# The inverse root of the query and key norm on VectorE, and other steps and places for the norms

## The diff under test

ScalarE's square root goes away. VectorE gets a new stage `dve_root`: from the bits of the mean square it makes a first value of the inverse root, improves it in three rounds of three instructions, and folds in the epsilon; `dve_scale` keeps only the multiplication of the 1024 columns. The chain's semaphore counts 16 links instead of 8. In the first layer `cos`, `turn`, `v`, `add`, `scale`, `kturn`, `qturn` and `proj` get other steps. In every step, in both layers, VectorE's norms (`norm`, `normx`, `norm3`) now stand ahead of the maxima of the scores, and GpSimd's roots for them ahead of the masks and residuals.

```diff
@@ -43,6 +43,9 @@
 NVA = 4
 CLEARED = 5 + 2 * NVA + 2
 SCALES = 5
+ROUNDS = 3
+LINKS = 3 * ROUNDS + 7
+ROOT_BITS = float(0x5f3759df)
 
 
 def weight_group(e):
@@ -70,9 +73,9 @@
 BANKS_UNTIL = 8 * B - 4
 FIRST, LAST = -35, 8 * JOBS + 15
 AT = (
-    dict(stat=-21, norm=-20, tokens=-19, kq0=-18, kq1=-17, cos=-17, turn=-16, sums=-16, v=-15, add=-15, root=-15,
-         scale=-14, kturn=-13, qturn=-12, column=-11, vb=-3, kcb=-2, maxima=-2, mx=-1, ec=2,
-         out0=10, out1=11, on=12, proj=13),
+    dict(stat=-21, norm=-20, tokens=-19, kq0=-18, kq1=-17, cos=-16, turn=-15, sums=-16, v=-12, add=-14, root=-15,
+         scale=-13, kturn=-12, qturn=-11, column=-11, vb=-3, kcb=-2, maxima=-2, mx=-1, ec=2,
+         out0=10, out1=11, on=12, proj=16),
     dict(statx=-22, normx=-21, stat=-21, norm=-20, affine=-19, pre=-17, tokens=-16, kp=-15, qp=-13, v=-12, bias=-11,
          column=-11, qcb=-10, ck=-9, cq=-7, m3c=-6, vb=-3, kcb=-2, maxima=-2, mx=-1, ec=2,
          out0=10, out1=11, otc=11, on=12, proj=13, res=14, stat3=15, norm3=16, affine3=17, gateT=21, gate=22),
@@ -436,7 +439,7 @@
         b_full = [sem(f"b_full{n}") for n in range(3)]; b_done = [sem(f"b_done{n}") for n in range(3)]
         stats = sem("stats"); mvs = sem("mvs"); roots = sem("roots"); normed = sem("normed")
         statsx = sem("statsx"); mvsx = sem("mvsx"); rootsx = sem("rootsx"); normedx = sem("normedx"); affined = sem("affined")
-        ckm = sem("ckm"); scales = sem("scales"); rope = sem("rope"); chain = sem("chain"); sqrts = sem("sqrts")
+        ckm = sem("ckm"); scales = sem("scales"); rope = sem("rope"); chain = sem("chain")
         col0 = sem("col0"); classed = sem("classed"); qcb = sem("qcb"); kcb = sem("kcb"); vb = sem("vb"); biased = sem("biased")
         s_ps = sem("s_ps"); s_max = sem("s_max"); ms = sem("ms"); mc = sem("mc")
         t_ps = sem("t_ps"); exps = sem("exps"); masked = sem("masked")
@@ -709,7 +712,7 @@
 
             ps = spot(kind, n)
             after(pe, *given(kind, n))
-            pe.wait_ge(chain, 8 * CHAIN[n] + 8)
+            pe.wait_ge(chain, LINKS * CHAIN[n] + LINKS)
             o = 0 if kind == "kturn" else C
             for blk in range(2):
                 if is_class(n):
@@ -1068,15 +1071,9 @@
             ps = spot(f"kq{j}", n)
             if j == 0:
                 after(act, rope, 4 * n - 1)
-                after(act, chain, 8 * CHAIN[n] - 7)
+                after(act, chain, LINKS * (CHAIN[n] - 1) + 1)
             act.activation(qk[:, j, :], ps[:, :], ACT.Copy)
             act.activation(sq[:, j, :], ps[:, :], ACT.Square).then_inc(b_done[USE[f"kq{j}", n][0]], 1)
-
-        def act_root(act, n):
-
-            act.wait_ge(chain, 8 * CHAIN[n] + 2)
-            v = (slice(0, B), slice(0, HEADS)) if is_class(n) else (slice(0, P), slice(0, 64))
-            act.activation(root0[v], msq[v], ACT.Sqrt).then_inc(sqrts, 1)
 
         def act_turn(act, n, kind):
 
@@ -1214,8 +1211,6 @@
                     act_maxima(act, n)
                 for n, g in pv_group(s):
                     act_out(act, n, g)
-                for n in who(s, "root"):
-                    act_root(act, n)
 
         def act_expert_tile(act, m, n):
 
@@ -1336,27 +1331,36 @@
         def dve_sums(dve, n):
 
             v, squares, x, o = chain_of(n)
-            k = 8 * CHAIN[n]
+            k = LINKS * CHAIN[n]
             dve.wait_ge(*taken("k" if is_class(n) else "kq1", n))
             dve.tensor_reduce(ss[v], squares.rearrange("p (h d) -> p h d", d=D), AX, ALU.add).then_inc(chain, 1)
             dve.wait_ge(chain, k + 1)
             dve.tensor_scalar(msq[v], ss[v], 1.0 / D, 1e-30, ALU.mult, ALU.max).then_inc(chain, 1)
 
+        def dve_root(dve, n):
+
+            v, squares, x, o = chain_of(n)
+            k = LINKS * CHAIN[n]
+            dve.wait_ge(chain, k + 2)
+            dve.tensor_scalar(root0[v].bitcast(I32), msq[v].bitcast(I32), -0.5, ROOT_BITS, ALU.mult, ALU.add).then_inc(chain, 1)
+            for m in range(ROUNDS):
+                dve.wait_ge(chain, k + 3 * m + 3)
+                dve.scalar_tensor_tensor(tmp[v], root0[v], -0.5, root0[v], ALU.mult, ALU.mult).then_inc(chain, 1)
+                dve.wait_ge(chain, k + 3 * m + 4)
+                dve.tensor_tensor(tmp[v], tmp[v], msq[v], ALU.mult).then_inc(chain, 1)
+                dve.wait_ge(chain, k + 3 * m + 5)
+                dve.scalar_tensor_tensor(root0[v], tmp[v], 1.5, root0[v], ALU.add, ALU.mult).then_inc(chain, 1)
+            dve.wait_ge(chain, k + LINKS - 4)
+            dve.tensor_scalar(tmp[v], root0[v], 1e-6, 1.0, ALU.mult, ALU.add).then_inc(chain, 1)
+            dve.wait_ge(chain, k + LINKS - 3)
+            dve.reciprocal(tmp[v], tmp[v]).then_inc(chain, 1)
+            dve.wait_ge(chain, k + LINKS - 2)
+            dve.tensor_tensor(ss[v], root0[v], tmp[v], ALU.mult).then_inc(chain, 1)
+
         def dve_scale(dve, n):
 
             v, squares, x, o = chain_of(n)
-            k = 8 * CHAIN[n]
-            dve.wait_ge(sqrts, CHAIN[n] + 1)
-            dve.reciprocal(tmp[v], root0[v]).then_inc(chain, 1)
-            dve.wait_ge(chain, k + 3)
-            dve.tensor_tensor(tmp[v], tmp[v], msq[v], ALU.mult).then_inc(chain, 1)
-            dve.wait_ge(chain, k + 4)
-            dve.tensor_tensor(tmp[v], tmp[v], root0[v], ALU.add).then_inc(chain, 1)
-            dve.wait_ge(chain, k + 5)
-            dve.tensor_scalar(tmp[v], tmp[v], 0.5, 1e-6, ALU.mult, ALU.add).then_inc(chain, 1)
-            dve.wait_ge(chain, k + 6)
-            dve.reciprocal(ss[v], tmp[v]).then_inc(chain, 1)
-            dve.wait_ge(chain, k + 7)
+            dve.wait_ge(chain, LINKS * CHAIN[n] + LINKS - 1)
             if not is_class(n):
                 dve.wait_ge(rope, 4 * n + 4)
             by_head = lambda t: t.rearrange("p (h d) -> p h d", d=D)
@@ -1499,6 +1503,12 @@
                     dve_class_key_scores(dve, n)
                 for n in who(s, "gate"):
                     dve_gate(dve, n)
+                for n in who(s, "normx"):
+                    dve_norm_x(dve, n)
+                for n in who(s, "norm"):
+                    dve_norm(dve, n)
+                for n in who(s, "norm3"):
+                    dve_second_out(dve, n)
                 dve_max(dve, s)
                 for n in who(s, "proj"):
                     dve_add(dve, n)
@@ -1508,22 +1518,18 @@
                     dve_class_query_max(dve, n)
                 for n in who(s, "maxima"):
                     dve_maxima(dve, n)
-                for n in who(s, "normx"):
-                    dve_norm_x(dve, n)
-                for n in who(s, "norm"):
-                    dve_norm(dve, n)
                 for n in who(s, "statx"):
                     dve_stat_x(dve, n)
                 for n in who(s, "stat"):
                     dve_stat(dve, n)
-                for n in who(s, "norm3"):
-                    dve_second_out(dve, n)
                 for n in who(s, "stat3"):
                     dve_second(dve, n)
                 for n in who(s, "scale"):
                     dve_scale(dve, n)
                 for n in who(s, "sums"):
                     dve_sums(dve, n)
+                for n in who(s, "root"):
+                    dve_root(dve, n)
                 if s == CLASS_AT[0]["norm"]:
                     dve_scales(dve)
                     dve_clear(dve)
@@ -1651,7 +1657,7 @@
 
             pool.wait_ge(*taken("kq1", n))
             if n:
-                pool.wait_ge(chain, 8 * CHAIN[n - 1] + 8)
+                pool.wait_ge(chain, LINKS * CHAIN[n - 1] + LINKS)
             settle(pool)
             pool.tensor_tensor(by_head(ya), by_head(qk), rope_table("cos", 0, D), ALU.mult).then_inc(rope, 1)
 
@@ -1799,15 +1805,15 @@
             pool.memset(half[:, :], -0.5).then_inc(h_one, 1)
             pool.wait_ge(h_one, 6)
             for s in range(FIRST, LAST):
-                pool_mask(pool, s - 1)
-                for n in who(s, "res"):
-                    pool_residual(pool, n)
                 for n in who(s, "normx"):
                     root(pool, NORMX[n], ve2, mv2, rstd2, mvsx, rootsx)
                 for n in who(s, "norm"):
                     root(pool, NORM[n], ve, mv, rstd, mvs, roots)
                 for n in who(s, "norm3"):
                     root(pool, SECOND[n], ve3, mv3, rstd3, r_mv, r_rstd)
+                pool_mask(pool, s - 1)
+                for n in who(s, "res"):
+                    pool_residual(pool, n)
                 for n in who(s, "add"):
                     pool_turned(pool, n)
                 for n in who(s, "cos"):
```

## The program it belongs to

```python
def _layernorm(x):
    return (x - mean(x)) / sqrt(var(x) + 1e-5)

def _rms_norm(x, w, eps=1e-6):
    d = x.shape[-1]
    rms = jnp.linalg.norm(x, axis=-1, keepdims=True) * d ** (-0.5)
    return w * (x / (rms + eps))

def _L0_attn_ref(x, W_kqv, W_proj, q_norm_w, k_norm_w):      # x = layernorm(h)
    k, q, v = jnp.split(x @ W_kqv.T, 3, axis=2)              # 16 heads of 16
    ...
    q = q * cos + _rotate_half(q) * sin
    k = k * cos + _rotate_half(k) * sin
    q = _rms_norm(q, q_norm_w)
    k = _rms_norm(k, k_norm_w)
    scores = jnp.einsum('bhtd,bhsd->bhts', q, k) / jnp.sqrt(jnp.float32(D))
    scores = jnp.where(causal[None, None], -jnp.inf, scores)
    att = jax.nn.softmax(scores, axis=-1)
    y = jnp.einsum('bhts,bhsd->bhtd', att, v)
    return y.transpose(0, 2, 1, 3).reshape(B, T, C) @ W_proj.T
```

## Baseline

| | |
|---|---|
| median of 3 executions | 968.14 us (968.01 to 971.96) |
| profiled execution: its time, its span | 974.39 us, 972.4 us |
| TensorE matmuls busy | 748.7 us (77%) |
| TensorE weight loads busy | 549.0 us (56%) |
| VectorE busy | 490.8 us (50%) |
| ScalarE busy | 325.7 us (33%) |
| GpSimd busy | 358.5 us (37%) |
| chain that ended last, by engine | PE 62%, DVE 19%, DMA 8%, issue 6%, ACT 3%, POOL 2% |

### Profiler output for the unedited kernel

One profiled execution on the slowest core, in us unless ns is written; L12 is line 12 of the kernel. 1 busy time (PEld: TensorE's weight loads), 2 busy tenths in 40 slices (PEclk: granted clock), 3 DMA queues, 4 the chain that ended last, 5 costly groups with the idle time before them and its releaser, 6 DMA issues.

```text
span 972.4 us, 19125 instructions
## 1 busy us (share of the span) xinstructions
PE 748.7 (77%) x7124; PEld 549.0 (56%) x7125; DVE 490.8 (50%) x1547; ACT 325.7 (33%) x509; POOL 358.5 (37%) x469
## 2 busy tenths in 40 slices
PE   0046476788689788898888999988885299999996
PEld 0046143455455556665565666665543298888885
DVE  8993435654754565655346445435213443343332
ACT  0001131554554454343434434433331132223220
POOL 6682150442653444552333542422213112222221
PEclk9999985897899799999999999999896599999998
DMA  3017510000000000000000000000006931111110
GB/s 107 0 34 198 193 52 0 1 1 1 2 1 2 1 2 1 2 1 1 2 1 23 1 23 23 1 23 23 23 23 216 345 117 43 57 49 44 38 48 1
DMA packets 31780, 42.00 MB, mean 43 GB/s; under 512 B 14003, under 2 KB 22732, under 8 KB 31440
## 3 DMA queue, kind: packets, MB, share of 16 engines
q1 hardware_dynamic: 25456, 29.03, 9.2%
q0 software_dynamic: 3072, 8.42, 3.0%
q10 hardware_dynamic: 3168, 3.41, 1.2%
HBM read 31.90 MB, written 9.99 MB: 43 GB/s over the span
## 4 chain that ended last, share of the span: by engine, by line
PE 62%; DVE 19%; DMA 8%; issue 6%; ACT 3%; POOL 2%; ACTq 0%; DVEq 0%; POOLq 0%
PE psT L791 9%; PE psB L822 7%; PE psT L979 5%; PE psB L993 5%; PE psB L795 5%; DMA rows<-x_rows,idx 4%; PE psB L816 4%; PE psT L682 3%; PE psB L704 3%; DMA out<-rows 3%; PE psB L873 3%; DVE SJ L1374 2%; PE psB L692 2%; PE psB L742 2%; DVE NM L1378 2%
## 5 line engine op out<-in xcount | busy, mean ns | idle before, releaser
L791 PE MATMUL psT<-QF,KM 32*128 32x257 f32 (+2 forms) x1024 | 154.5, 392 | 23.6 <-ACT PT L1140 9.3
L795 PE MATMUL psB<-KM,QF 32*128 32x256 f32 (+2 forms) x1024 | 150.0, 414 | 7.3 <-DVE NM L1374 6.5
L1378 DVE TENSOR_REDUCE NM<-psB 128x2 f32<-128x512 f32 x128 | 82.5, 687 | 112.7 <-PE psB L795 112.7
L1374 DVE CUSTOM_DVE_ANT_0 SJ<-psB,tableb 128x129 bf16<-128x129 f32 (+1 forms) x256 | 76.4, 356 | 101.7 <-PE psB L795 101.5
L791 PEld LDWEIGHTS psT<-QF,KM 32*128 32x128 f32 x1024 | 81.8, 194 | 63.1 <-issue 36.7
L795 PEld LDWEIGHTS psB<-KM,QF 32*128 32x128 f32 x1024 | 88.3, 200 | 13.9 <-DVE NM L1374 10.6
L1142 ACT ACTIVATE PT<-psT 128x1028 f32<-128x1028 f32 x64 | 65.8, 1028 | 87.9 <-PE psT L802 78.2
L979 PE MATMUL psT<-xT,rows 128*128 128x128 f32 x768 | 93.3, 282 | 0.0
L979 PEld LDWEIGHTS psT<-xT,rows 128*128 128x128 f32 x768 | 90.3, 197 | 0.9
L1610 DVE TENSOR_SCALAR rows<-psT,b1t 128x128 f32<-128x128 f32 x192 | 54.1, 345 | 68.2 <-PE psT L979 68.2
L993 PE MATMUL psB<-w,rows 128*128 x384 | 86.7, 380 | 0.0
(11 more groups left out here) (326 smaller groups left out, 1428.9 us busy)
## 6 DMA issues: line engine op xcount, KB each, us to landing
w<-in_w SPq DMA_DIRECT2D x8, 1024.0 KB, 13.4
w1a<-in_w SPq DMA_DIRECT2D x8, 512.0 KB, 7.0
w1b<-in_w SPq DMA_DIRECT2D x8, 512.0 KB, 13.9
x_rows<-rows SPq DMA_DIRECT2D x7, 513.0 KB, 4.0
x_lane<-xs_sb ACTq DMA_DIRECT2D x32, 64.0 KB, 2.4
rows<-x_lane SPq DMA_DIRECT2D x28, 64.0 KB, 2.5
wqkv<-in_wqkv SPq DMA_DIRECT2D x2, 768.0 KB, 6.5
x_rows<-rows ACTq DMA_DIRECT2D x2, 513.0 KB, 10.5
```

Source lines behind the costliest of these rows:

```text
L791: pe.matmul(score_t_ps(n, h, i), key_of(n, h, slice(1 + i * P, 1 + (i + 1) * P)), query_of(n, h, slice(q0, T)), start=True, stop=False, sk ...
L795: mm = pe.matmul(score_ps(m, h, i), query_of(m, h, slice(1 + i * P, 1 + (i + 1) * P)), key_of(m, h, slice(0, 1 + (i + 1) * P) if layer_of( ...
L1374: e = dve.tensor_tensor_reduce(SJ[:, h % 2, j, 0:1 + (j + 1) * P], score_ps(n, h, j), tabb("mask")[:, P * (1 - j):T], 1.0, NEG, ALU.add, A ...
L1378: e = dve.tensor_reduce(NM[n % 2][:, :, c:c + 1], bank(5 + h % 2)[:, :].rearrange("p (j q) -> p j q", j=2), AX, ALU.max)
```

## Measured

New time over old: 1.0092, so slower.

| | before | after |
|---|---|---|
| median | 968.6 us (968.01 to 971.96) | 979.51 us (978.7 to 980.84) |
| profiled execution: its time, its span | 974.39 us, 972.4 us | 978.76 us, 976.7 us |
| VectorE busy | 490.8 us | 515.6 us |
| ScalarE busy | 325.7 us | 304.3 us |

The change makes the kernel slower: the ratio to the kernel before is 1.0092, 95% interval 1.0063 to 1.0121, about 9 us more. (The median before is 968.6 us here and not 968.14, as a fourth execution ran beside the change.) The forecast was 940 us.

What follows compares the result with a forecast made beforehand. TensorE was taken to set the first layer's pace, busy 81%, its idle time being what could be won. Of 43 us of waits two thirds, 28 us, would stay: 968 less 28 is 940 us, range 922 to 960 us.

Steps and rivals of the forecast that it cites:

- The gain: First layer: TensorE's waits for exponentials, scaled queries and keys, and normed tokens go, 30.8 us read, 43 us over seven pairs.
- two thirds of it stays: First layer: of the 43 us of TensorE waits removed, 28 us were expected to remain as gain.
- the room for the new instructions: VectorE, first layer: eight more short steps, 1.8 us a pair, 13 us over seven, fit into its idle 39%.
- the sum: Whole kernel: 968 us less 28 us of TensorE's first-layer idle time is 940 us.
- a short step at 0.23 us: VectorE's root, first layer: each of eight added steps a pair was taken as about 0.23 us.
- The rival: Both layers: norms waiting for GpSimd's root, and first-layer root rounds, delay maxima; 2 us in 16 pairs, about 978 us; slower 0.07.
- The second layer: It keeps its places but for the norms, so its effect on the time was counted as zero.

## Looking back

### Why the prediction was wrong

**The main cause.** The inverse root on VectorE, in one block of thirteen instructions, makes the kernel slower. With the square root put back on ScalarE alone, and the new steps and the new order of the norms kept, the ratio to the kernel before was 0.9876 instead of 1.0092: the root on VectorE costs 2.2%, about 21 us. The norms ahead of the maxima give 1.7%, about 16 us: alone they made a ratio of 0.9834, and with their order alone undone in the change the ratio rose from 1.0092 to 1.0265. What the new steps are worth stays open. The ratio is 0.9834 for the norms alone and 0.9876 for norms and new steps, a loss of 0.4% that is within their intervals (0.9759 to 0.991 and 0.9806 to 0.9945); but in the two profiled executions the stretch from the class tokens' projection to the last exponential of the second layer was 17 us longer with the new steps. A loss of 2.2%, a gain of 1.7% and a loss of 0.4% make the measured 0.9%; as each was read against the next, that sum is no proof of them.

**The gain was foreseen rightly, and in the stretch that I had read all of it came.** I had read that TensorE waits 30.8 us between 176 and 360 us for the exponentials behind the table loads, for the scaled queries and keys and for the normed tokens, and that the change takes these waits away. In the trace after the change none of them is left in that stretch. Over the whole first layer I had set them at 43 us; from 100 to 420 us they went from 40.9 to 11.7 us.

**The step that failed was "two thirds of it stays".** 29.8 us came back as another wait, that for the maxima of the scores, so of the 30.8 us nothing stayed, where I had allowed for a loss of one third. I had taken the room for the new instructions from VectorE's busy share: 39% idle, and 1.8 us more a pair. But the chain stands in VectorE's list as one block behind the maxima of one step and ahead of those of the next: in one pair it ran from 247.85 to 254.06 us, and only at 254.62 us came the next maxima. TensorE had other work for the first 1.2 us of it and then waited 6.83 us for the score banks. What counted was the block's length at that place: 3.6 us undisturbed, 3.9 to 6.5 us in the six pairs of that stretch, with waits of 1.8 to 6.8 us behind it, 28.1 us in all. Two runs show that place and length are the cause. With two of three rounds left out, 1.56 us less in each chain, the kernel took 13 us less (ratio 0.9955). With all instructions kept but spread over three steps it took 16 to 17 us less (ratio 0.9922), so the amount of work on VectorE was not what cost.

**What the sum left out.** I had counted only TensorE's idle time. From the first to the last exponential of the first layer (busy PE, PEld, DVE, ACT, POOL, and TensorE's mean clock third from the end) the kernel before, the change, the change with the square root back on ScalarE, and the kernel before with the norms ahead alone took:

```profile
174.50:438.10 263.60, 221.90 (x2252) 151.61 (x2252) 155.19 (x643) 126.11 (x209) 124.46 (x167) 0.90 0.01 2
175.60:442.30 266.70, 221.32 (x2244) 150.30 (x2244) 174.31 (x689) 107.76 (x191) 127.73 (x168) 0.88 0.01 2
171.90:425.00 253.10, 218.07 (x2244) 147.56 (x2244) 155.81 (x641) 125.38 (x209) 126.51 (x168) 0.92 0.01 2
171.20:416.20 245.00, 211.65 (x2252) 145.75 (x2252) 152.63 (x642) 125.67 (x208) 123.19 (x168) 0.94 0.01 2
```

Putting the square root back took 13.6 us off this stretch, 10.4 of them idle time of TensorE. The norms alone took 18.6 us off it; only 8.3 of them were idle time, and 10.3 came from the same 2252 matmuls taking less time at a mean clock of 0.94 instead of 0.90. That trace is of one of that kernel's two faster executions (946.75 us), so the size is rough, and no run separates the clock from the waits.

**The durations were taken from a quiet place.** I priced a short step at 0.23 us, which is right as a median. But in five of the six pairs between 176 and 362 us one instruction of the chain waited for GpSimd's addition of the rotated halves, and in the sixth the mean square just ahead of the chain did. The three lines of a round show it in their last figure (min, median, max in ns):

```profile
L1348 DVE SCALAR_TENSOR_TENSOR tmp<-root x27: 161/225/2311, 105.0 to 358.7; 128x64 f32<-128x64 f32 x24, 8x16 f32<-8x16 f32 x3
L1350 DVE TENSOR_TENSOR tmp<-tmp,msq x27: 161/225/2297, 105.2 to 358.9; 128x64 f32<-128x64 f32 x24, 8x16 f32<-8x16 f32 x3
L1352 DVE SCALAR_TENSOR_TENSOR root<-tmp,root x27: 161/226/2274, 105.4 to 359.2; 128x64 f32<-128x64 f32 x24, 8x16 f32<-8x16 f32 x3
```

With that addition cut from 1024 to 64 columns, which leaves out most of the rotation's sine part, the chains of the same six pairs took 3.6 to 4.4 us, and the kernel 9 us less (ratio 0.9997). This too is smaller than I had then expected (13 to 18 us), and 18.5 of the 28.1 us of waits were left, so most of them do not hang on the addition. The trace before had a sign of it, in a step of the old chain whose longest instance was five times its median:

```profile
L1354 DVE TENSOR_TENSOR tmp<-tmp,root x9: 163/226/1179, 110.4 to 360.1; 128x64 f32<-128x64 f32 x8, 8x16 f32<-8x16 f32 x1
```

The Trainium skill, "SBUF — State Buffer", section "Who interferes with whom", states this as a rule: a VectorE instruction with two inputs in SBUF contends with a GpSimd instruction that reads SBUF, and so can a tensor_scalar in a two-port mode, and the one that comes second is blocked until the other ends. The trace agrees: 2.27 to 2.31 us instead of 0.23 for the instructions with two SBUF inputs, and 1.87 us for the tensor_scalar that makes the first value (0.16 to 0.19 undisturbed). The maxima, with one input in PSUM, kept their 0.28 and 0.41 us under the same addition (at 283.95 and 284.16 us).

**The rival was half right.** I had named, as the way to a slower kernel, a norm that waits for GpSimd's root ahead of the maxima, together with the root's rounds. The norm does wait (0.64 and 0.91 us at 258 and 263 us, without a wait of TensorE behind it), but with the norms put behind the maxima again, and the rest of the change kept, the kernel was slower still, at a ratio of 1.0265. The rounds were the cause. The 978 us that it gave lie close to the 979.5 us measured by luck: it had 2 us in each of 16 pairs, in both layers, while the runs show six waits of 1.8 to 6.8 us in the first layer and a gain from the norms.

**The second layer was not zero.** From its first to its last exponential it takes 276.2 us before the change and 273.0 us with the norms alone, and 280.7 to 282.9 us in the change and in every run that kept its new steps. The time line after the change shows a part of it: the first layer's output projection, moved by three steps, now falls for the last pair but one into the second layer's first steps, where one bank serves all such work (at 448 us; before the change it stood ahead of them, at 431 us). TensorE at 448 us:

```profile
448.10 1.99 PE L876 MATMUL psB<-wout,ONT 128*128 128x256 f32 x8
450.88 0.92 PE L707 MATMUL psB<-hnT,wqkv 128*128 128x256 f32 x3 [0.78 <-DVE rows L1448]
```

The projection and the wait until VectorE has read it are 2.8 us of the 4.5 us that the change adds; but the projection's own 2.0 us are only moved here out of the first layer, and new is the wait of 0.8 us. The rest stays open. No run moved the projection alone, so its share is read from the traces only, and what the other new steps did in the first layer was not separated from it.

### What to carry to other kernels

Room for added work on an engine is not its idle share but the gap at the very place in its queue: write down what stands right behind the new block, who waits for that, and how much other work that one has in stock. A chain of short dependent instructions can be cut into parts of about one such gap; here the same thirteen instructions in three parts cost 16 us less than in one. And before moving small VectorE steps to another step of a schedule, look at what GpSimd does there, and at the maximum of a row beside its median.

### What was not expected of the hardware

A VectorE instruction of 64 columns in the chain took up to 2.31 us, ten times its median, beside a GpSimd addition of 2.36 us. Which instruction was hit changed from pair to pair with the moment at which GpSimd came to its addition: in the pair at 318 us it was the mean square ahead of the chain, 3.48 us instead of 0.20 (it waited for a mask and the addition), and the chain itself then took 3.9 us. And ScalarE lost fourteen table loads of 1.28 us between 108 and 358 us, and TensorE the 9.3 us for which it waited behind them, and yet the kernel became slower.
